# x3's sum per chunk, in products of 32 result rows with four fields side by side, and the last block's first dense layer split

## The diff under test

x3's sum is made for each chunk by itself. A product has S of one field and 32 samples as the stationary matrix (128 rows by 32 columns) and w2 of that field as the moving one (128 columns); four fields go to the four groups of 32 partitions of `pair_ps`. Ten rounds of four (the last has three) accumulate the 39 fields, two rounds in each of five half steps. ScalarE then copies `pair_ps` to `x3_sb`, a product with `fold_sb` (four unit matrices of 32, one below the other) adds the four groups and turns the result, and ScalarE copies it into `out2`. Chunks 0 and 1 of a block are done in slot k = 2, chunk 2 in slot 3 and chunk 3 in slot 4. In the slots k = 2 and 3, S of the chunk before is made by half step 10 rather than 17. In the last block the first dense layer has four banks of its own: its parts from x1, the dense inputs and x2 are made before x3's sum is ready, the part from x3 last, and each piece of 128 has its own activation and signal.

```diff
-OUT2_AT = range(11, 27)
...
+LATER = ((12, 13, 14, 16, 17), 18, 19)
+X3_AT = {2: [(0, (1, 3, 4, 6, 8), 9, 10), (1,) + LATER], 3: [(2,) + LATER], 4: [(3,) + LATER]}
 H1_AT, H1_ACT_AT = range(27, 27 + H1 // 128), 31
...
-S_AT = ((1, 4, 6, 9), (10, 12, 14, 17), (2, 6, 11, 17), (2, 6, 11, 17))
+S_AT = ((1, 4, 6, 9), (11, 12, 14, 17), (2, 5, 7, 10), (2, 5, 7, 10))
...
+        x3_sb = sb("x3_sb", [128, MAPS])
+        fold_sb = sb("fold_sb", [128, CB])
...
+        last_banks = v_ps + a_ps
...
                     if h == HALVES - 1 and exists(t, k + 2):
                         act.wait_ge(a_done, 4 * t + k + 3)
                         nc.scalar.activation(a_sb[:, :], pair_ps[0:3 * F0, :], ACT.Copy).then_inc(a_ready, 1)
-                    if step == OUT2_AT[-1] + 1:
-                        act.wait_ge(out2_done, tile + 1)
...
-                    if step == H1_ACT_AT:
+                    for c, rounds, copied, turned_at in X3_AT.get(k, ()) if exists(t, k - 1) else ():
+                        if h == copied:
+                            act.wait_ge(x3_done, 4 * t + c + 1)
+                            nc.scalar.activation(x3_sb[:, :], pair_ps[:, 0:MAPS], ACT.Copy).then_inc(x3_ready, 1)
+                        if h == turned_at:
+                            act.wait_ge(out2_done, 4 * t + c + 1)
+                            nc.scalar.activation(out2[:, CB * c:CB * (c + 1)], s_ps[:, 0:CB],
+                                                 ACT.Copy).then_inc(out2_ready, 1)
+                    if step == H1_ACT_AT and is_last(t, k):
+                        for m in range(H1 // 128):
+                            act.wait_ge(last_h1_done, m + 1)
+                            nc.scalar.activation(h1_sb[:, m, :], last_banks[m][:, 0:BT], ACT.Relu,
+                                                 bias=bt1_sb[:, m:m + 1]).then_inc(last_h1_ready, 1)
+                        for m in range(H2 // 128):
+                            act.wait_ge(last_h2_done, m + 1)
+                            last = nc.scalar.activation(h2_sb[:, m, :], [pair_ps, x1_ps][m][:, 0:BT], ACT.Relu,
+                                                        bias=bt2_sb[:, m:m + 1])
+                        last.then_inc(h2_ready, 1)
...
+            dve.wait_ge(eye_in, 16)
+            nc.vector.tensor_reduce(fold_sb[:, :], eye_sb[:, 0:128].rearrange("p (j b) -> p b j", j=4),
+                                    axis=AX.X, op=ALU.add).then_inc(fold_ready, 1)
...
+            def h1_x0_dense(m, to, tile):
+                cols = slice(m * 128, (m + 1) * 128)
+                nc.tensor.matmul(to, wt1_sb[:, 0, cols], out0[:, bass.ds(tile * BT, BT)], start=True, stop=False)
+                nc.tensor.matmul(to, wt1d_sb[:, cols], dense_sb[:, bass.ds(tile * BT, BT)], start=False, stop=False)
...
                             pe.wait_ge(h2_ready, tile + 1)
+                        if k in X3_AT:
+                            pe.wait_ge(x3_ready, 4 * t + k)
                         nc.tensor.matmul(pair_ps[0:3 * F0, :], sel_a, x0t[:, (k + 2) % 4, :],
                                          start=True, stop=True).then_inc(a_done, 1)
...
-                    if step is not None and step in OUT2_AT:
...
-                        for f in range(F0 * q // len(OUT2_AT), F0 * (q + 1) // len(OUT2_AT)):
-                            mm = nc.tensor.matmul(s_ps[:, 0:BT], w2_sb[:, f, :], s_sb[:, f, :],
-                                                  start=(f == 0), stop=(f == F0 - 1))
...
-                    if step is not None and step in H1_AT:
+                    for c, rounds, copied, turned_at in X3_AT.get(k, ()) if exists(t, k - 1) else ():
+                        if h in rounds:
+                            if h == rounds[0]:
+                                pe.wait_ge(late_in, 16 * LATE)
+                                pe.wait_ge(s_ready, tile_of(t, c + 1, 0))
+                                if k == 2 and c == 1:
+                                    pe.wait_ge(x3_ready, 4 * t + c)
+                                elif exists(t, k + 1):
+                                    pe.wait_ge(a_ready, 4 * t + k + 2)
+                            for r in range(2 * rounds.index(h), 2 * rounds.index(h) + 2):
+                                for j in range(4):
+                                    f = 4 * r + j
+                                    if f < F0:
+                                        mm = nc.tensor.matmul(pair_ps[CB * j:CB * (j + 1), 0:MAPS],
+                                                              s_sb[:, f, CB * c:CB * (c + 1)], w2_sb[:, f, :],
+                                                              start=(r == 0), stop=(f + 4 >= F0))
+                            if h == rounds[-1]:
+                                mm.then_inc(x3_done, 1)
+                        if h == turned_at:
+                            pe.wait_ge(x3_ready, 4 * t + c + 1)
+                            products = sum(a < turned_at for a in diag_at)
+                            pe.wait_ge(s_ready, tile_of(t, k - 1, 0) + products)
+                            nc.tensor.matmul(s_ps[:, 0:CB], x3_sb[:, :], fold_sb[:, :],
+                                             start=True, stop=True).then_inc(out2_done, 1)
...
+                    if isinstance(t, int) and t == B // BT - 1 and k == PER_BT and h == S_AT[0][2] + 1:
+                        pe.wait_ge(sum0_done, 4 * t + 4)
+                        pe.wait_ge(macs, mac_count(tile_of(t, PER_BT, 0) - 1, GROUPS - 2, 3))
+                        pe.wait_ge(scaled_ready, SCALED * tile_of(t, PER_BT, 0))
+                        for m in range(H1 // 128):
+                            h1_x0_dense(m, last_banks[m][:, 0:BT], t)
+                    if isinstance(t, int) and t == B // BT - 1 and k == PER_BT and h in (LATER[1], LATER[2]):
+                        for m in range(2 * (h - LATER[1]), 2 * (h - LATER[1]) + 2):
+                            nc.tensor.matmul(last_banks[m][:, 0:BT], wt1_sb[:, 1, m * 128:(m + 1) * 128],
+                                             s_sb[:, F0, :], start=False, stop=False)
+                    if step == H1_AT[0] and is_last(t, k):
+                        pe.wait_ge(out2_ready, 4 * tile + 4)
+                        for m in range(H1 // 128):
+                            nc.tensor.matmul(last_banks[m][:, 0:BT], wt1_sb[:, 2, m * 128:(m + 1) * 128], out2[:, :],
+                                             start=False, stop=True).then_inc(last_h1_done, 1)
+                        for q in range(H1 // 128):
+                            pe.wait_ge(last_h1_ready, q + 1)
+                            for m, bank in enumerate((pair_ps, x1_ps)):
+                                mm = nc.tensor.matmul(bank[:, 0:BT], wt2_sb[:, q, m * 128:(m + 1) * 128],
+                                                      h1_sb[:, q, :], start=(q == 0), stop=(q == H1 // 128 - 1))
+                                if q == H1 // 128 - 1:
+                                    mm.then_inc(last_h2_done, 1)
...
+                    if step is not None and step in H1_AT and not is_last(t, k):
                         m = H1_AT.index(step)
                         if m == 0:
-                            pe.wait_ge(out2_ready, tile + 1)
+                            pe.wait_ge(out2_ready, 4 * tile + 4)
                             pe.wait_ge(sum0_done, 4 * tile + 4)
                             wait_x0_turned(t, k)
                         cols = slice(m * 128, (m + 1) * 128)
                         to = turn_ps[:, m * BT:(m + 1) * BT]
-                        nc.tensor.matmul(to, wt1_sb[:, 0, cols], out0[:, bass.ds(tile * BT, BT)],
-                                         start=True, stop=False)
+                        h1_x0_dense(m, to, tile)
                         nc.tensor.matmul(to, wt1_sb[:, 1, cols], s_sb[:, F0, :], start=False, stop=False)
-                        nc.tensor.matmul(to, wt1_sb[:, 2, cols], out2[:, :], start=False, stop=False)
-                        mm = nc.tensor.matmul(to, wt1d_sb[:, cols], dense_sb[:, bass.ds(tile * BT, BT)],
-                                              start=False, stop=True)
+                        mm = nc.tensor.matmul(to, wt1_sb[:, 2, cols], out2[:, :], start=False, stop=True)
...
                         if s == 0 and tile is not None and k == 1:
-                            pe.wait_ge(out2_ready, tile + 1)
+                            pe.wait_ge(out2_ready, 4 * t)
+                        if s == 0 and k > 2:
+                            pe.wait_ge(out2_ready, 4 * t + k - 1)
+                        if s == 3 and k == 2:
+                            pe.wait_ge(out2_ready, 4 * t + 1)
```

More of the change, by code:

```diff
@@ L230, in dlrm_tower @@
         s_ready = sem("s_ready")
+        fold_ready = sem("fold_ready")
+        x3_done = sem("x3_done")
+        x3_ready = sem("x3_ready")
         out2_done = sem("out2_done")
+        last_h1_done = sem("last_h1_done")
+        last_h1_ready = sem("last_h1_ready")
```

(30 more changed lines are left out.)

## The computation

```python
x0 = e                                    # [512, 39, 16], gathered rows of 39 tables
for W in (f0, f1, f2):                    # [39*39, 128], [128*39, 128], [128*39, 128]
    z = einsum('bfd,bgd->bfgd', x0, xk)   # xk is x0 at first
    xk = einsum('bpd,pm->bmd', z.reshape(b, f * g, d), W)
    outs.append(xk)
result = concatenate(outs, axis=1).sum(axis=-1)     # [512, 384]
h = maximum(concatenate([result, dense_ctx], axis=1) @ W_top1 + b_top1, 0)   # 400 -> 512
h = maximum(h @ W_top2 + b_top2, 0)                                          # 512 -> 256
y = h @ W_top3
```

## Baseline

| | before |
|---|---|
| time, median of 3 runs | 762.99 us (757.17 to 763.2) |
| the profiled execution's own time | 763.79 us |
| its span | 761.9 us |
| TensorE busy | 696.1 us (91%) |
| VectorE busy | 620.5 us (81%) |
| ScalarE busy | 488.0 us (64%) |
| mean granted TensorE clock | 0.978 |

### Its profile

How to read it: one execution, slowest core, us unless ns; L and a number is a source line. 1 busy time by engine, 2 the same in 40 slices (tenths; PEclk the granted TensorE clock), 3 DMA queues, 4 the chain that set the end, 5 groups by cost and what they waited for, 6 DMA issues and landing times.

```text
span 761.9 us, 12254 instructions
## 1 busy us (share of the span) xinstructions
PE 696.1 (91%) x3327; PEld 499.4 (66%) x3327; DVE 620.5 (81%) x1409; ACT 488.0 (64%) x1659; POOL 258.4 (34%) x247
## 2 busy tenths in 40 slices
PE   3759899999999989999999899999999999999977
PEld 0336567666767867666767666666767777667756
DVE  1628999999998857999999656999999875999950
ACT  2126768677775647767785546768777655877841
POOL 5735617148413508128512403405721000211010
PEclk9969999999999999999999999999999999999989
DMA  6161120203020200203020210111211020110000
GB/s 210 48 231 27 24 66 18 72 3 89 3 84 4 74 14 5 85 2 84 10 77 10 52 42 2 53 35 33 60 34 54 1 85 0 34 52 1 1 0 1
DMA packets 23422, 33.96 MB, mean 45 GB/s; under 512 B 7815, under 2 KB 10615, under 8 KB 22966
## 3 DMA queue, kind: packets, MB, share of 16 engines
q1 hardware_dynamic: 18230, 31.84, 13.7%
q0 software_dynamic: 5120, 1.29, 1.9%
HBM read 9.13 MB, written 0.00 MB: 12 GB/s over the span
## 4 chain that ended last, share of the span: by engine, by line
PE 50%; DVE 25%; issue 10%; ACT 2%; DVEq 1%; DMA 0%; SPq 0%; ACTq 0%
DVE sums L627 12%; PE x_ps L745 10%; PE v_ps L720 6%; PE v_ps L722 5%; PE s_ps L773 5%; PE v_ps L721 5%; PE a_ps L721 4%; PE a_ps L722 4%; PE a_ps L720 4%; DVE z_sb L600 3%; DVE scaled L570 2%; DVE sums L575 2%; PE s_ps L852 2%; DVE scaled L560 1%; PE pair_ps L801 1%
## 5 line engine op out<-in xcount | busy, mean ns | idle before, releaser
L428 ACT ACTIVATE scaled<-a_ps,x0c 128x128 f32<-128x128 f32 x1216 | 351.1, 383 | 215.2 <-PE a_ps L722 211.7
L627 DVE SCALAR_TENSOR_TENSOR sums<-v_ps,x0c,sums 128x128 f32<-128x128 f32 x768 | 215.4, 341 | 54.4 <-PE v_ps L722 54.1
L386 POOL TENSOR_TENSOR diag_sb<-x0c,eye_sb 128x320 f32<-128x320 f32 x64 | 68.1, 1063 | 350.5 <-PE s_ps L852 350.3
L370 POOL DMA_INDIRECT e_sb<-in_tables,ids_now x140 | 163.7, 1169 | 50.4 <-issue 38.4
L720 PE MATMUL v_ps<-w_hi,x_hi 128*128 128x512 f32 x320 | 176.3, 551 | 2.3 <-DVE sums L616 1.1
L745 PE MATMUL x_ps<-z_sb,w_sb 117*128 117x512 f32 (+1 forms) x210 | 116.2, 635 | 25.7 <-DVE z_sb L600 22.2
L722 PE MATMUL v_ps<-w_hi,x_lo 128*128 128x512 f32 x320 | 128.1, 400 | 0.0
L721 PE MATMUL v_ps<-w_lo,x_hi 128*128 128x512 f32 x320 | 127.7, 399 | 0.0
L720 PE MATMUL a_ps<-w_hi,x_hi 128*128 128x512 f32 (+1 forms) x320 | 124.8, 390 | 0.0
L721 PE MATMUL a_ps<-w_lo,x_hi 128*128 128x512 f32 (+1 forms) x320 | 124.2, 388 | 0.0
L722 PE MATMUL a_ps<-w_hi,x_lo 128*128 128x512 f32 (+1 forms) x320 | 123.7, 387 | 0.0
(11 more groups left out here) (77 smaller groups left out, 654.9 us busy)
## 6 DMA issues: line engine op xcount, KB each, us to landing
b_sb<-a_sb SPq DMA_DIRECT2D x300, 78.0 KB
w_sb<-in_w SPq DMA_DIRECT2D x1, 2496.0 KB
e_sb<-in_tables,ids_now POOLq DMA_INDIRECT x140
s_sb<-in_w SPq DMA_DIRECT2D x2, 1024.0 KB, 5.1
wt_sb<-in_wt SPq DMA_DIRECT2D x1, 768.0 KB
s_sb<-in_w SPq DMA_DIRECT2D x1, 512.0 KB, 9.8
wt_sb<-in_wt SPq DMA_DIRECT2D x1, 512.0 KB
w_raw<-in_w0a SPq DMA_DIRECT2D x1, 409.5 KB
```

The lines of the kernel that those rows point to most:

```text
L370: pool.indirect_dma_start(out=e_sb[0:rows, i, :], out_offset=None, in_=tables, in_offset=bass.IndirectOffsetOnAxis(ap=ids_now[0:rows, 0, i ...
L386: nc.gpsimd.tensor_tensor(diag_sb[:, s % 2, :, :], x0c[:, (k - 1) % 4, s:s + 1, :].broadcast_to([128, SB, F0 + 1]), mask.rearrange("p (b a ...
L428: last = nc.scalar.activation(scaled[:, s % 2, to, j, :], bank[:, j * MAPS:(j + 1) * MAPS], ACT.Copy, scale=x0c[:, k % 4, s, lo + j:lo + j ...
L627: nc.vector.scalar_tensor_tensor(out=sums[:, s % 2, j, :], in0=v_ps[n % 2][:, j * MAPS:(j + 1) * MAPS], scalar=x0c[:, k % 4, s, lo + j:lo ...
```

## Measured

The kernel now needs 1.2% more time.

The changed kernel takes 770.02 us (median of 10 runs, 766.91 to 773.93), the kernel before beside it 761.83 us (median of 10, 756.37 to 763.2). The ratio is 1.0116, with an interval of 1.0086 to 1.0147: about 1% slower, and clear of the noise. The profiled execution took 768.61 us with a span of 766.8 us; that of before took 763.79 us with a span of 761.9 us, so the two traces differ by 4.9 us where the medians differ by 8.2 us. The trace of before is of an execution longer than all ten of its runs, that of after lies in the shorter half of its own.

What follows compares the result with a forecast made beforehand. TensorE and VectorE were both held almost full in slots without dense layers, TensorE alone limiting the dense-layer slot, and the tail one chain. 763 + 4 (slots) - 13 (tail) = 754 us, 8 in 10 between 738 and 774 us.

Steps and rivals of the forecast that it cites:

- The tail, -13 us: After the last tile: 7 us saved on x3 by four products running at once, about 6 us on the first dense layer.
- A chunk in the slots, 4.2 us: Inside the slots, each of 15 chunks costs ten rounds, a folding product and five shape changes: about 4.2 us, 63 us together.
- The three old sums, 33 us: Inside the slots, the three old x3 sums go away and give back 33 us.
- Waits around the old sums, 8 us: Inside the slots, waits around the three old x3 sums go away too, some 8 us.
- Slack in the eight slots that get x3, 18 us: Eight slots that get new work absorb about 2 us each, 18 us in all.
- The sum: Whole kernel: 763 us, slots +4 us and tail -13 us, giving 754 us.
- The other side: Slots: shape changes cost twice as much, 22 us over 15 chunks, nothing absorbed, about 776 us; slower by over 1%: 0.22.

## Afterwards

### Why the prediction was wrong

The kernel became 8 us slower (770.02 us against 761.83 us) where 754 us was predicted. The main cause is the change of the array's shape around each short stretch of 32-column products; a stretch is what lies between the full-array products of one half step and the next, here two rounds of four narrow products. With full-array products in place of the narrow ones (one for each round of four) and everything else of the change kept (x3's sum is then not computed), the kernel took 750.11 us: 20 us less than the changed kernel, and 12 us less than the kernel before. With the narrow shape kept but only 8 of 39 products a chunk it took 753.87 us, still 4 us more than with the ten full-array products a chunk. In the timelines a stretch of two rounds takes 0.77 to 0.81 us and the same stretch with two full products 0.44 to 0.45 us, so 0.33 to 0.36 us are lost by going there and back. The Trainium skill, "TensorEngine Tiling (Array Packing)", Key Properties, says that changing the tiling mode, unlike changing only the tile, drains TensorE. The traces agree: the first weight load of a narrow stretch starts 0.33 us after the start of the full product before it, where that of a full-array product starts together with it.

That explains why the kernel is slower than before. That it is slower than predicted has further causes, since the prediction had counted changes of shape; step by step:

- **The tail, -13 us: right in sum.** From the start of the last group's last product to the end the trace went from 33.4 to 20.6 us, 12.8 us less. That rests on four narrow products running at once. They do: a further round of four costs 0.21 to 0.23 us in a stretch at full clock, as much as one full product (0.22 us). The Trainium skill, "TensorEngine Tiling (Array Packing)", Theoretical Speedup, gives up to four times for a dimension of 32 or less. This trace comes close to it. The sizes inside missed in both directions. x3's last ten rounds took 3.8 us and not 2.8 us: the clock granted in them was 0.60 on average, so most of them ran at 1.2 of 2.4 GHz, after 0.89 us in which TensorE had stood idle. And 3.2 us of dense products now stand in front of the last S product: its input was ready at 751.79 us, and it began at 754.21 us. They alternate between 128 and 16 rows and take 0.42 us each, where products that follow others of 128 rows take 0.22 us. What follows x3 became 6.6 us shorter although the copy and the folding product are in it, where 5 us were expected. That the sum came out within 0.2 us is in part luck.
- **A chunk in the slots, 4.2 us: too low.** The step priced a change of shape there and back at 0.2 to 0.3 us, from a dense product with 16 rows that took 0.41 us where its neighbour took 0.22 us. That is the way there alone. The next product of the same chain, back on 128 rows, pays again:

```profile
749.92 0.42 PE turn_ps L785 x2
```

  Both together are 0.39 us. For the narrow products it is 0.33 to 0.36 us against two full products. Five stretches take 3.9 to 4.05 us, and with the folding product, for which the end of a slot is 0.5 us longer, a chunk comes to about 4.5 us: 67 to 68 us for 15 chunks and not 63.
- **The three old sums, 33 us: the largest miss.** The step that failed here is "the three old sums, 33 us", which is three times the 11.00 us that the sum takes in the tail. But there the granted clock was 0.68 on average for the first 6.8 us, so more than half of that time at 1.2 GHz, and the full 2.4 GHz only afterwards. Inside the slots, at full clock, three fields take 0.66 us, so a block's 39 take 8.6 us and three blocks 26 us. Seven us of the expected return were never there.
- **Waits around the old sums, 8 us: at most 6 us came back.** The three slots with dense layers became 18.2 us shorter in all. They held about 18 of the 39 fields of each old sum, some 12 us, so about 6 us are left. The waits of TensorE for the copy of the old sum, which are gone, were 1.7, 1.7 and 1.4 us. The granted clock in these slots was higher by chance or by the change (0.97, 0.94 and 1.00 before, 1.00, 0.97 and 1.00 after), by estimate worth up to 3.5 us. Both together are more than 6 us, and how they share it stays open.
- **Slack in the eight slots that get x3, 18 us: right.** The slots k = 2 took about 9 us more products each and grew by 5.6 us; the slots k = 3 took about 4.5 us and grew by 3.1 to 3.9 us. That is 18 us absorbed.
- **The sum.** The last group's last product came 17.7 us later in the trace instead of 4 us. Four to 5 us of the difference are the chunk, 7 us the price of the old sums, 2 us what was left for waits. The last is a remainder, so that the terms add up is no proof of it.
- **The other side.** It was named: changes of shape at twice the price, 776 us. The price was 1.3 to 1.4 times what was taken, and the old sums' price did the rest. The measured 770.02 us lie inside the 738 to 774 us given, on the side that had 0.22. The places of S, moved with the change, play no part by themselves: moved alone, the ratio was 1.0005 (0.9978 to 1.0032). With the dense layer alone ahead, the ratio was 0.9963 (0.9901 to 1.0024), too wide to say whether the 4.4 us that its trace shows in the tail are kept.

Still open: why the same chunks in two stretches of five rounds gave back so little (766.93 us, against 770.02 us), though they need some 17 to 19 us less of TensorE; longer waits for VectorE's `z_sb` (27.7 us against 19.5 us) are seen, their cause was not tested. And 3 us lie between the difference of the medians (8.2 us) and that of the traces (4.9 us). The granted clock in the slots with dense layers would account for them by the estimate above, which one trace of each kernel can't show.

### What to carry to other kernels

Four 32-column products side by side do as much in the time as one full product, but each stretch of them inside full-array work costs a further 0.3 to 0.4 us; with two rounds a stretch that nearly doubles their price (0.81 against 0.45 us). Keep them for a place where nothing of the other shape lies between, such as a tail, and count the crossings before the products, both ways of each. That holds for products of few rows too: put those of one shape together rather than in turn. When work moves, price its old place by the clock and the interval of that place: a duration from a tail with the clock at 0.68 is no price for the middle of the kernel.

### What the runs showed of the hardware

A single narrow product of 32 columns between full ones took 0.52 us, longer than two full products (0.45 us). A product of 16 rows between products of 128 rows cost 0.39 us more than two of its neighbours' intervals, there and back. Where the shape changes, the weight load was not hidden behind the product before it: it started 0.04 us before its own narrow product, where that of a full product started 0.24 us before, together with the preceding product.

Time on a nearly full TensorE came back in very different shares. Of 25 to 27 us taken away in 75 small pieces 21 us returned in the slots; of 32 us of full-array products taken away 19 us returned; of 17 to 19 us gained by making the same rounds in two long stretches a chunk instead of five short ones, only about 3 us. The last suggests, without showing it, that an even spread over the half steps can be worth more than the time that it costs.

The spread between runs of one kernel goes with the granted clock: of 23 runs of the kernel before, the fastest took 755.77 us at a mean clock of 0.986, and the one with the lowest clock, 0.971, took 764.2 us.
